# Attention stage: norms applied on ScalarE, small steps done per pair, and a new order of work

### What is the reference?

```python
h = layernorm(x)                                   # no weights
k = h per head, divided by its norm;  v = h @ W_write.T;  beta = sigmoid(h @ W_beta.T)
# gated delta rule in chunks: A = (I + tril(beta k k^T * L, -1))^-1
# v_new = A (beta v) - A (beta k * decay) @ S;  o = (k * de) @ S + tril(k k^T * L) @ v_new
# S = total_decay * S + (k * dw)^T @ v_new
x = x + h + o @ W_read.T
h2 = layernorm(x)
scores = softmax(h2 @ gate_w.T)                    # 64 experts
w, ids = top_k(scores, 8);  w = w / w.sum()
x = x + h2 + sum over the 8 experts of w * (silu(h2 @ g.T) * (h2 @ u.T)) @ d.T
```

### What does the change do?

Both norms leave VectorE. They become one ScalarE pass each, rstd * x + shift, with two small ScalarE steps ahead of it that form minus the mean and then the shift. Nine kinds of small step (the powers for rstd of the first norm and for the key norms, the maximum on the key norms, the sum of the beta logits, their exponential and the sigmoid, the negated logit maximum, the softmax scaling with what follows it, the payload) are done for two tiles in one instruction. The order of the steps is new on TensorE, VectorE, ScalarE and GpSimd, and the border between two slots is put elsewhere in it: a phase that was named prep is now mostly named inverse, and so on, so that the softmax, the top 8 and the ranks of a pair now stand in the same slot as its scatters. On TensorE and VectorE the inverses of the two tiles are now a step apart instead of side by side.

```diff
+            def norm_scale_pair(tile):
+                pool.wait_ge(veps_d, no(tile) + 2)
+                need(pool, h_d, no(tile) - 2)
+                pool.tensor_tensor(rstd[:, both(tile), 0], veps[:, both(tile), 0], const("half", 0, 2), ALU.pow).then_inc(rstd_d, 1)
 
...
+            def key_scale_pair(tile):
+                m = pair_no(tile)
+                pool.wait_ge(ssm_d, m + 1)
+                pool.tensor_tensor(rn[:, both(tile), :], ss[:, both(tile), :], const("half").unsqueeze(1).to_broadcast([P, 2, H]),
+                                   ALU.pow).then_inc(rn_d, 1)
+
...
+                prep, inverse, scan, route, place = stages(t, q)
+
+                def each(pair, step, *args):
+                    for tile in pair:
+                        step(tile, *args)
+
+                a, b = slice(0, 1), slice(1, 2)
+                each(inverse[a], residual)
+                each(route[a], norm_scale2)
+                each(inverse[b], keys_for_state)
+                each(inverse[b], residual)
+                each(route[b], norm_scale2)
+                each(inverse, make_u)
+                each(place[a], scatter)
+                each(inverse[a], decayed_kT)
+                each(prep[a], key_scale_pair)
+                each(prep[a], keys)
+                each(prep[a], keys_for_state)
+                each(upcoming(t, q)[a], norm_scale_pair)
+                each(prep[b], keys)
+                each(inverse[b], decayed_kT)
+                each(place[b], scatter)
+
...
+            def norm(tile):
+                n, s = no(tile), tile[1]
+                act.wait_ge(mv_d, n + 1)
+                act.activation(nmean[:, s, :], mv[:, s, 0:1], ACT.Copy, scale=-1.0).then_inc(nmean_d, 1)
+                act.wait_ge(rstd_d, pair_no(tile) + 1)
+                act.wait_ge(nmean_d, n + 1)
+                act.activation(shift[:, s, :], nmean[:, s, :], ACT.Copy, scale=rstd[:, s, :]).then_inc(shift_d, 1)
+                act.wait_ge(shift_d, n + 1)
+                need(act, xh_d, n - 1)
+                need(act, kdw_d, n - 1)
+                need(act, hT_p, n - 1)
+                act.activation(h[:, s % 2, :], x[:, s, :], ACT.Identity, bias=shift[:, s, :], scale=rstd[:, s, :]).then_inc(h_d, 1)
+
+            def norm2(tile):
+                step, s = tile
+                n = no(tile)
+                act.wait_ge(mv2_d, n + 1)
+                act.activation(nmean2[:, s, :], mv2[:, s, 0:1], ACT.Copy, scale=-1.0).then_inc(nmean2_d, 1)
+                act.wait_ge(rstd2_d, n + 1)
+                act.wait_ge(nmean2_d, n + 1)
+                act.activation(shift2[:, s, :], nmean2[:, s, :], ACT.Copy, scale=rstd2[:, s, :]).then_inc(shift2_d, 1)
+                act.wait_ge(shift2_d, n + 1)
+                before(act, h2_stored, tile)
+                need(act, HT_p, n - 1)
+                act.activation(h2[:, s % 2, :], x2[:, s % 2, :], ACT.Identity, bias=shift2[:, s, :], scale=rstd2[:, s, :]).then_inc(h2n_d, 1)
+
...
+                each(inverse[a], norm)
+                each(route[a], take_T11)
+                each(scan[a], exp_beta_pair)
+                each(route[a], take_M21)
+                each(inverse[a], squares)
+                each(place, norm2)
+                each(inverse[b], norm)
+                each(route[b], take_T11)
+                each(inverse[b], squares)
+                each(route[a], take_ks)
+                each(place, take_h2T)
+                each(route[b], take_M21)
+                each(inverse[a], take_hT)
+                each(route[a], take_Z12)
+                each(route[b], take_ks)
+                each(inverse[b], take_hT)
+                each(route[b], take_Z12)
+                each(inverse[a], take_v)
+                each(place, exp_logits)
+                each(inverse[b], take_v)
+                each(inverse[a], take_kT)
+                each(route[a], take_oT)
+                each(inverse[b], take_kT)
+                each(route[b], take_oT)
 
...
-            def norm(tile):
-                n, s = no(tile), tile[1]
-                dve.wait_ge(rstd_d, n + 1)
-                need(dve, xh_d, n - 1)
-                need(dve, kdw_d, n - 1)
-                need(dve, hT_p, n - 1)
-                dve.tensor_scalar(h[:, s % 2, :], x[:, s, :], mv[:, s, 0:1], rstd[:, s, :], ALU.subtract, ALU.mult).then_inc(h_d, 1)
 
...
+            def beta_sum_pair(tile):
+                dve.wait_ge(eb_p, no(tile) + 2)
+                parts = beta_b[:, 0:4 * H].rearrange("p (b g h) -> p b g h", b=2, g=2)
+                dve.tensor_copy(ebh[:, :, :], parts[:, :, 0, :]).then_inc(ebh_d, 1)
+                dve.wait_ge(ebh_d, pair_no(tile) + 1)
+                dve.tensor_tensor(eb[:, both(tile), :], ebh[:, :, :], parts[:, :, 1, :], ALU.add).then_inc(ebs_d, 1)
+
+            def sigmoid_pair(tile):
+                dve.wait_ge(eb_d, pair_no(tile) + 1)
+                need(dve, vnew_d, no(tile) - 2)
+                dve.tensor_scalar(eb[:, both(tile), :], eb[:, both(tile), :], 1.0, None, ALU.add).then_inc(eb1_d, 1)
+                dve.wait_ge(eb1_d, pair_no(tile) + 1)
+                dve.reciprocal(beta[:, both(tile), :], eb[:, both(tile), :]).then_inc(beta_d, 1)
 
...
+            def logit_shift_pair(tile):
+                n = no(tile)
+                dve.wait_ge(lmax_d, n + 2)
+                need(dve, ex_d, n)
+                dve.tensor_scalar(nmax[:, :, :], lmax[:, :, 0:1], -1.0, None, ALU.mult).then_inc(nmax_d, 1)
+
+            def scores_pair(tile):
+                n, m = no(tile), pair_no(tile)
+                dve.wait_ge(ex_d, n + 2)
+                dve.reciprocal(esum[:, :, :], esum[:, :, :]).then_inc(rsum_d, 1)
+                dve.wait_ge(rsum_d, m + 1)
+                dve.tensor_tensor(score[:, :, :], ex[:, :, :], esum[:, :, :].to_broadcast([P, 2, E]), ALU.mult).then_inc(score_d, 1)
+                hold(dve, (c_loaded, 32), (score_d, m + 1))
+                for b in range(2):
+                    dve.max(top[:, b, :], score[:, b, :]).then_inc(top_d, 1)
+                hold(dve, (c_loaded, 32), (top_d, n + 2))
+                for b in range(2):
+
+                    dve.match_replace(out=rest[:, b, :], in_to_replace=top[:, b, :], in_values=score[:, b, :], imm_value=-1.0).then_inc(rest_d, 1)
+                dve.reduce_sum(tsum[:, 0, :], top[:, :, :], axis=AX.X).then_inc(tsum_d, 1)
+                for b in range(2):
+                    dve.max_index(tidx[:, b, :], top[:, b, :], score[:, b, :]).then_inc(tidx_d, 1)
+                dve.wait_ge(rest_d, n + 2)
+                need(dve, R_p, n)
+                dve.tensor_scalar(sel[:, :, :], rest[:, :, :], 0.0, None, ALU.is_lt).then_inc(sel_d, 1)
...
-                each(inverse, first_z)
-                for tile in inverse:
-                    turn_z(tile, 0)
-                each(place, take_ranks)
-                each(prep, norm)
-                each(place, one_hot)
-                masks(0)
+                each(place, logit_max)
+                each(route[a], new_values)
+                each(inverse[a], key_norms_pair)
+                each(place[a], logit_shift_pair)
+                each(scan[a], horner, 0, 2)
+                each(scan[b], horner, 0, 0)
+                each(scan[a], turn_z, 1)
+                each(inverse[b], low_hT)
+                each(scan[a], take_zuT, 1)
+                each(scan[b], horner, 0, 1)
+                each(place[a], scores_pair)
+                each(scan[b], horner, 0, 2)
+                each(route[a], take_o)
+                each(scan[a], horner, 1, 0)
+                each(scan[b], turn_z, 1)
+                each(route[b], new_values)
+                each(route[a], new_state)
+                each(scan[b], take_zuT, 1)
+                each(scan[a], horner, 1, 1)
+                each(route[a], low_oT)
+                each(route[b], take_o)
+                each(scan[a], horner, 1, 2)
+                each(scan[b], horner, 1, 0)
+                each(scan[a], turn_z, 2)
+                each(route[b], new_state)
+                each(route[b], low_oT)
+                each(scan[a], take_zuT, 2)
+                each(scan[b], horner, 1, 1)
+                each(route[a], project)
+                each(scan[a], horner, 2, 0)
+                each(scan[b], horner, 1, 2)
+                each(route[b], project)
+                each(scan[b], turn_z, 2)
+                each(place[a], take_ranks)
+                each(inverse[a], beta_sum_pair)
+                each(scan[b], take_zuT, 2)
+                each(inverse[a], sigmoid_pair)
+                each(place[b], take_ranks)
+                each(inverse[a], attention)
+                each(place[a], one_hot)
+                each(scan[b], horner, 2, 0)
+                each(inverse[b], attention)
+                each(upcoming(t, q)[a], stats)
+                each(place[a], slot_rows)
+                each(inverse[a], first_z)
+                each(inverse[a], turn_z, 0)
 ```

(199 more changed lines are left out.)

99 lines of the change are left out of this document (28 added, 71 removed).

### What did one profiled run look like?

The page is one execution under the profiler, slowest core; times in us unless marked ns, Lnnn a source line. Parts: engine busy times, 40 slices in busy tenths (PEclk is TensorE's granted clock), DMA queues, the critical chain, the costliest instruction groups (busy, mean ns, idle before and its releaser), DMA issues.

```text
span 5716.0 us, 148158 instructions
## 1 busy us (share of the span) xinstructions
PE 5419.8 (95%) x39556; PEld 4942.7 (86%) x39557; DVE 2353.1 (41%) x5671; ACT 1811.3 (32%) x3614; POOL 3196.6 (56%) x2384
## 2 busy tenths in 40 slices
PE   7988889889884999999999999999999999999998
PEld 6777778778774999999999999999999999999998
DVE  6787788778773222222222222222222222222222
ACT  2222222222211333333333333333333333333333
POOL 4566666666655555555555555555555555455554
PEclk9999898999887999999999999999999999999999
DMA  2110110110102545545455455555554544555554
GB/s 81 35 31 29 35 35 24 35 35 24 35 28 84 111 106 119 109 106 123 106 122 111 105 122 108 119 109 108 118 110 105 124 108 106 120 110 116 112 109 103
DMA packets 258622, 505.27 MB, mean 88 GB/s; under 512 B 118434, under 2 KB 118691, under 8 KB 249700
## 3 DMA queue, kind: packets, MB, share of 16 engines
q0 software_dynamic: 138640, 287.15, 26.7%
q1 hardware_dynamic: 119764, 214.89, 11.4%
HBM read 320.40 MB, written 181.48 MB: 88 GB/s over the span
## 4 chain that ended last, share of the span: by engine, by line
PE 67%; DMA 1%; issue 0%; ACT 0%; ACTq 0%; DVE 0%; SPq 0%; POOLq 0%; POOL 0%
PE bank L1540 20%; PE bank L1542 20%; PE bank L1541 20%; PE bank L1534 4%; PE bank L1561 3%; DMA out<-y,slot_b 0%; DMA raw<-in_w_experts 0%; DMA slot_b<-slots 0%; DMA xg<-h_rows,slot_b 0%; ACTq L1473 0%; ACT whi L1466 0%; DVE wlo L1338 0%; ACTq L1472 0%; POOLq L1438 0%; ACT xhi L1487 0%
## 5 line engine op out<-in xcount | busy, mean ns | idle before, releaser
L1540 PE MATMUL bank<-whi,xhi 128*128 x4352 | 1514.2, 348 | 13.7 <-issue 7.5
L1541 PE MATMUL bank<-wlo,xhi 128*128 x4352 | 1467.2, 337 | 0.0
L1542 PE MATMUL bank<-whi,xlo 128*128 x4352 | 1466.9, 337 | 0.0
L1431 POOL DMA_INDIRECT out<-y,slot_b x544 | 865.6, 1591 | 915.4 <-DMA out<-y,slot_b 592.8
L1424 POOL DMA_INDIRECT xg<-h_rows,slot_b x549 | 545.3, 993 | 876.8 <-DMA slot_b<-slots 266.4
L1353 DVE TENSOR_TENSOR hm<-sg,bank 128x384 f32<-128x384 f32 x544 | 301.6, 555 | 1622.6 <-ACT sg L1492 1622.6
L1540 PEld LDWEIGHTS bank<-whi,xhi 128*128 128x128 f32 x4352 | 817.3, 188 | 39.9 <-issue 38.4
L1358 DVE TENSOR_TENSOR hlo<-bank,hhi 128x384 fp32r<-128x384 f32 x544 | 303.5, 558 | 1300.1 <-ACT hhi L1497 1300.1
L1541 PEld LDWEIGHTS bank<-wlo,xhi 128*128 128x128 f32 x4352 | 818.2, 188 | 0.0
L1542 PEld LDWEIGHTS bank<-whi,xlo 128*128 128x128 f32 x4352 | 816.3, 188 | 0.0
L1338 POOL TENSOR_TENSOR wlo<-raw,whi 128x3072 f32 (+1 forms) x128 | 696.8, 5444 | 58.7 <-ACT whi L1466 46.1
(11 more groups left out here) (209 smaller groups left out, 7576.8 us busy)
## 6 DMA issues: line engine op xcount, KB each, us to landing
raw<-in_w_experts SPq DMA_DIRECT2D x66, 2304.0 KB, 10.1
x<-in_x SPq DMA_DIRECT2D x66, 256.0 KB, 2.5
out<-x SPq DMA_DIRECT2D x64, 256.0 KB
h_rows<-h SPq DMA_DIRECT2D x64, 256.0 KB, 4.4
slot_b<-slots SPq DMA_DIRECT2D x549, 1.0 KB, 1.7
xg<-h_rows,slot_b POOLq DMA_INDIRECT x549
out<-y,slot_b POOLq DMA_INDIRECT x544, 4.7
slots<-pay,posi POOLq DMA_INDIRECT x512, 2.1
```

Source lines behind the costliest of these rows:

```text
L1431: pool.indirect_dma_start(out_d, bass.IndirectOffsetOnAxis(ap=slot_b[:, j, 0:1], axis=0), y[:, j % 4, :], None, compute_op=ALU.add).then_i ...
L1540: nc.tensor.matmul(out, hi, w_hi[:, bass.ds(at, width)], start=start, stop=False)
L1541: nc.tensor.matmul(out, hi, w_lo[:, bass.ds(at, width)], start=False, stop=False)
L1542: return nc.tensor.matmul(out, lo, w_hi[:, bass.ds(at, width)], start=False, stop=stop)
```

### How long did it take before?

| | before |
|---|---|
| median of three runs | 5719.04 us |
| profiled execution, its own time | 5718.21 us |
| span of its trace | 5716.0 us |
| granted TensorE clock, mean over the span (share of full) | 0.965 |
| attention, 900 to 1100 us: TensorE / VectorE / ScalarE / GpSimd busy | 180.04 / 159.64 / 48.20 / 131.57 us, clock 0.91 |
| attention's end, 1700 to 1800 us: the same | 26.51 / 48.42 / 7.62 / 49.33 us, clock 0.59 |
| experts, 2100 to 2500 us: the same | 398.95 / 99.89 / 144.04 / 211.54 us, clock 1.00 |
| second norm on VectorE, starts of its six passes between 1000 and 1120 us | first at 1008.8, last at 1116.1 us |
| a ScalarE pass over 128x512 with a scale per row (expert stage) | 688 ns |

### What did the forecast say?

Neither TensorE nor VectorE was full; attention lost about 7 us per seam between slots. Saving 3.7 us a pair over 32 pairs gives 118 us, less 10 us longer drain, net about 108 us: 5611 us, range 5540 to 5695.

### What happened to the run time?

Run time went down by 2.6%.

The kernel after takes 5566.18 us (median of four runs, 5564.89 to 5575.74) against 5719.27 us before: a ratio of 0.9739, 95% interval 0.9728 to 0.9751, or 153 us less. The profiled execution has a span of 5573.7 us against 5716.0, so the traces account for 142.3 us of it. The table cuts both spans at vnew, VectorE's step that forms a tile's new values, of which there is one for each of the 64 tiles.

The account below looks back on a forecast made before the run.

Parts of the forecast that it names:

- The loss sits at the seam, in waits and in the clock that falls behind them: Attention, between two slots: TensorE waits 1.29 and 4.15 us, VectorE 4.8 us a pair; then clock 0.50 for 5 us.
- A seam costs about 7 us: Border between two attention slots: TensorE's two waits plus the slower clock after them cost about 7 us each time.
- The clock costs 1.5 to 2 us a seam: After the seam's waits, one 5 us stretch at clock 0.50, TensorE busy 3.65 us, costs another 1.5 to 2 us.
- VectorE is relieved of 4.8 us a pair by the norms and of about 2 us by the pairs: Attention, VectorE: both norms leave, 4.8 us a pair; pairing halves some dozen steps of 0.15 to 0.3 us, another 2 us.
- Half of the seam goes, 3.7 us a pair, 118 us in all: Attention slots: about half of the seam's cost disappears, 3.7 us a pair, 118 us over 32 pairs.
- The norms on ScalarE take about 0.69 us each; GpSimd saves two powers of 1.01 us: Attention: ScalarE takes four passes of about 0.69 us a pair, off the path; GpSimd saves two powers of 1.01 us.
- The drain gets 10 us longer: End of attention: softmax and ranking now run in the last slot, lengthening the drain by about 10 us.
- Slower, if ScalarE or TensorE is blocked on a later producer: Attention: norm or make_u behind GpSimd's eight scatters, about 8 us, adds 1.5 us a slot, 5770 us; slower given 0.11.

### Why was the prediction right in direction and range, and too small?

The main cause is the two halves of the change together: the new order of the steps, and the work taken off VectorE (both norms to ScalarE, small steps done for two tiles at once). Medians of all the kernels, in us:

| | single steps, norms on VectorE | norms on ScalarE | steps paired | both |
|---|---|---|---|---|
| old order | 5719 | 5775 | not run | 5784 |
| new order | 5692 | 5627 | 5604 | 5566 |

In the old order taking work off VectorE costs 50 to 65 us; in the new order the same work is worth 126 us (5692 to 5566), while the order by itself is worth about 30. Not all of these kernels were measured side by side, and by each one's ratio to the kernel before measured beside it the 126 us are 121. Two slots of each, that is one round of the hardware loop, in us, from the profiled runs:

| | two slots | TensorE busy | TensorE idle | granted clock | VectorE busy |
|---|---|---|---|---|---|
| before | 106.1 | 95.9 | 10.2 | 0.91 | 84.6 |
| old order, norms on ScalarE | 108.9 | 100.1 | 8.8 | 0.87 | 81.2 |
| old order, both | 109.9 | 99.1 | 10.8 | 0.87 | 83.0 |
| new order alone | 105.3 | 92.2 | 13.1 | 0.93 | 80.9 |
| new order, steps paired | 100.2 | 89.7 | 10.5 | 0.96 | 77.0 |
| new order, norms on ScalarE | 100.6 | 90.2 | 10.4 | 0.97 | 76.8 |
| after | 97.8 | 90.5 | 7.4 | 0.96 | 73.5 |

In the new order the time follows VectorE: from the order alone to the full change its busy time fell by 7.4 us and the two slots by 7.5 us, and the two kernels with half of the relief lie between. What the relief shortens there is mostly TensorE's idle time, 5.7 of the 7.5 us. In a stretch of 600 us TensorE waits 54.1 us for VectorE's short steps with all of the old load on VectorE, and under 10 us with the load gone. The order alone does the opposite: TensorE idles 2.9 us more, and is busy 3.7 us less, at a clock of 0.93 in place of 0.91.

In the old order the time doesn't follow VectorE at all. TensorE's long waits end at the seam, the border between two slots, on a chain through ScalarE or VectorE (second norm), TensorE (transpose, the corner product), GpSimd (U and Z of both tiles) and VectorE (first Z, then the ranks). VectorE itself waits there for GpSimd's Zc, and with the norms gone it waits longer: 79.9 us in 600 us, against 52.6 us. Nor is all of the relief real there. With the norms and the single steps gone VectorE is busy 1.6 us less, as other steps got longer, one of them from 0.16 to 3.6 us. What made these two kernels slower shows as clock: 0.87 in place of 0.91, with 3 to 4 us more busy time for the same products. At each of their seams the clock is down for 11 to 18 us, against 7 to 11 us at nearly all seams of the kernel before.

Point by point:

- *The loss sits at the seam, in waits and in the clock that falls behind them.* Right for the kernel before: waits of 4.15 and 1.29 us, then a stretch at 0.50 of the clock, which is its 1.2 GHz level. After, the clock stays at 1.00 at four of the six seams inside the loop's body between 600 and 1200 us. But once the seam is free, TensorE waits for VectorE's steps of the inverse instead, and the prediction had no term for that: the order alone brought about 30 us.
- *A seam costs about 7 us.* Wrong in its make-up. The wait of 4.15 us for slot_count comes at every second seam only (16.9 us in all, five times in 600 us). At the others TensorE waits 3.4 to 4.3 us at the turn of the loop, and the change leaves that idle time as it is, 23.3 us before and 24.0 us after, but not what follows it: the clock is down for 4 to 8 us there in place of 11.
- *The clock costs 1.5 to 2 us a seam.* Too small. That was read from one stretch of 5 us at 0.50; the clock is down for 7 to 8 us at a seam inside the loop's body and for 11 us at the turn. Of the 8.3 us that two slots got shorter, 5.4 us are the same matmuls at a granted clock of 0.96 instead of 0.91, and only 2.9 us are idle time. In terms of the clock alone: 9% of 106.1 us is 9.5 us, 4% of 97.8 us is 3.9 us, a difference of 5.6 us.
- *VectorE is relieved of 4.8 us a pair by the norms and of about 2 us by the pairs.* VectorE's busy time fell by 5.5 us a pair (84.6 to 73.5 us per two slots), and of that 1.8 us came with the order alone, from the same instructions. The pairing was taken for the small part; undone in the full change it costs 61 us, while the norms put back cost 38 us.
- *Half of the seam goes, 3.7 us a pair, 118 us in all.* Half of 7 us would be 3.5. It measured 4.0 us a pair (124.6 us over the 31 steps from first to last pair). This term came out near by luck: the seam was mis-sized, the clock too small, and the load that made most of the gain wasn't in the sum.
- *The norms on ScalarE take about 0.69 us each; GpSimd saves two powers of 1.01 us.* The norm took 0.81 us. For GpSimd the power on the key norms took 1.70 us for two tiles in place of 1.01 for one, and its busy time per two slots was 70.0 us against 69.5: no saving. Neither was a term of the sum.
- *The drain gets 10 us longer.* The drain is what runs behind the last pair's new values until the experts start. Wrong, and most of the 45 us that the forecast of 5611 us missed by lies here: from the last vnew to the first step of the experts it went from 94.7 to 76.1 us. Softmax, top 8 and ranks do stand in the last slot, but by the code there is now a slot less between vnew and the scatters. The forecast for this term and the measured one differ by 28.6 us; 6.6 us more come from the slots (124.6 against 118 us), and 11 us lie between the profiled run's 142.3 us and the medians' 153 us.
- *Slower, if ScalarE or TensorE is blocked on a later producer.* It didn't happen in the new order, but it is part of what happened when the norms went to ScalarE in the old one: ScalarE sat 5.51 us waiting for an rstd that GpSimd makes behind U and Z, and the kernel took 5775 us. The blocker was not the eight scatters that the prediction named.

A page of the Trainium skill bears on the parts that VectorE gave back: Perfetto Trace Analysis, section Optimizing Scalar/DVE Operations, says that grouping operations can help "if the engine is saturated", and that moving some to ScalarE may make sense when VectorE is. Read as a busy share, that condition doesn't tell the two cases apart here: VectorE was busy 80% of the time where the relief cost 65 us, and 77% where it brought 126 us. What TensorE waited for told them apart.

What stays open: the old order with pairs and norms was run with one placement of ScalarE's norms, at the start of its slot, and part of its loss may be that placement's. Which of the new order's many moves matter was not separated; the one that was tried alone, VectorE's ranks, first norm and one-hot ahead of the first Z, made the kernel slower (5772 us). The old order with the pairs alone was not run. Why the clock stood lower in the old order with the norms on ScalarE, although TensorE idled less, was not tried.

### What carries over to other kernels?

Relieving an engine that itself waited at the border of a software pipeline bought nothing here: read what ends the bottleneck engine's waits first, and offload from the engine that they name. Check too that its busy time falls by what was taken off; here it fell by 1.6 us of two slots in the old order and by 7.4 us in the new one. Reordering and offloading can be worth little or be harmful one by one and a lot together, so judge them together, and when one step moves, follow every input of it to the engine that makes it (here one power, behind two tiles' worth of other work). And idle time of TensorE costs more than itself where the granted clock falls behind it: here 2.9 us less idle came with 5.4 us less busy time for the same matmuls. The sum of the idle time alone doesn't tell it, though: the new order alone had more idle time than the kernel before and a higher clock.

### What did the runs show of the hardware?

The same VectorE instruction differs in length by what GpSimd does beside it. The kernel before, 300 to 1400 us: duration in ns, min/median/max.

```profile
L621 DVE TENSOR_SCALAR h<-x,mv,rstd x42: 534/1018/1651, 332.8 to 1392.5; 128x512 f32<-128x512 f32 x42
```

```profile
L666 DVE TENSOR_TENSOR Zc<-Zc,cst x42: 424/835/1246, 327.5 to 1388.9; 128x256 f32<-128x256 f32 x42
```

The kernel after, the same add of the first Z, and the norm on ScalarE:

```profile
L713 DVE TENSOR_TENSOR Zc<-Zc,cst x46: 415/418/440, 313.8 to 1394.1; 128x256 f32<-128x256 f32 x46
```

```profile
L518 ACT ACTIVATE h<-x,shift,rstd x46: 812/815/820, 301.4 to 1387.1; 128x512 f32<-128x512 f32 x46
```

The first norm is 534 ns at its shortest on VectorE, and 1018 ns at the median, where GpSimd mostly streams beside it; on ScalarE it is 812 to 820 ns always. In the old order the first tile's add of the first Z took 1.24 us, beside GpSimd's U of the other tile, and the second tile's 0.42 us; in the new order both take 0.42 us. The plainest case is the small addition ahead of beta in the old order with the norms on ScalarE: with single steps it started at 550.78 us and lasted 1.51 us, with paired ones it started at 496.30 us and lasted 3.56 us, and each time it ended within 0.05 us of the end of GpSimd's products for xh. In the kernel before, where the second norm stood in that place, it took 0.16 us. That GpSimd is the cause was not run by itself; it is read from what runs beside them. The Trainium skill's page SBUF — State Buffer, section SBUF: two separate sides, has it that VectorE and GpSimd share one port pair, held as an exclusive lock for a whole instruction; the spread from 534 to 1651 ns agrees with that, and ScalarE's 8 ns of spread too. The payload's 1218 ns and the token counter's 719 ns in the kernel after may be of the same kind; paired in the same way they took 163 and 170 ns in the old order.

At each turn of the loop between 600 and 1200 us TensorE stands still for 3.4 to 4.3 us with no releaser in the profile, in both kernels, and its clock falls after it, to 0.50 for the most part, over 11 us in the kernel before and 4 to 8 us in the one after. What it waits for was not tried.
